# Recurrence in chunks of 16 steps, the GRU 32 steps behind, five chunks in a loop body

### What is the reference?

```python
# layer 0: a network of oscillators, four derivative evaluations (RK4) a step
def _derivative(q, p, drive, coupling, bias):
    i_couple = jnp.tanh(q) @ coupling.T                  # 512 x 512
    dq = q - q ** 3 / 3.0 - p + drive + i_couple + bias
    dp = EPSILON * (q + ALPHA - BETA * p)
    return (dq, dp)
...
# layer 1: a GRU cell per step; its input is layer 0's output of the same step
def cell(h, x):
    gi = x @ W_ih + b_ih                                 # 512 x 1536, needs no h
    gh = h @ W_hh + b_hh                                 # 512 x 1536
    ...
    r = jax.nn.sigmoid(i_r + h_r)
    z = jax.nn.sigmoid(i_z + h_z)
    n = jnp.tanh(i_n + r * h_n)
    h_new = (1.0 - z) * n + z * h
    return (h_new, h_new)
...
x = x + _L0_cond_ref(cond_2048, cond_2048, x, L0_cond_coupling, L0_cond_bias)
x = x + _L1_cond_ref(cond_2048, x, L1_cond_W_ih, L1_cond_W_hh, L1_cond_b_ih, L1_cond_b_hh)
x = x + _L2_cond_ref(...)
x = x + _L3_cond_ref(...)
```

### Which lines change?

CH goes from 8 to 16, and with it LAG from 16 to 32; the number of chunks goes from 64 to 32. Each input product of the gates has 64 columns instead of 32, and 9 of the 144 matmuls stand in each step instead of 18. The loop over chunks 2 to 31 gets a body of five chunks (80 steps) and makes six iterations. With PEEL at 2 the new loop over range(2, PEEL) is empty. `gi` doubles in size, and the loads of the GRU's bias into it go from 8 to 16.

```diff
-CH = 8
+CH = 16
 LAG = 2 * CH
 NCH = T // CH
+PEEL, BODY = 2, 5
...
         chunk(0, True, False, False)
         chunk(1, True, True, False)
         yield
-        with eng.Fori(2, NCH) as c:
+        for c in range(2, PEEL):
             chunk(c, True, True, True)
+        with eng.Fori(0, (NCH - PEEL) // BODY) as n:
+            for c in range(BODY):
+                chunk(n * BODY + (PEEL + c), True, True, True)
         chunk(NCH, False, True, True)
         chunk(NCH + 1, False, False, True)
         yield
```

### What does the profiler show before the change?

One profiled execution on the slowest core, in us unless ns is written; L12 is line 12 of the kernel. 1 busy time (PEld: TensorE's weight loads), 2 busy tenths in 40 slices (PEclk: granted clock), 3 DMA queues, 4 the chain that ended last, 5 costly groups with the idle time before them and its releaser, 6 DMA issues. The chain is left out here.

```text
span 6590.5 us, 323755 instructions
## 1 busy us (share of the span) xinstructions
PE 5654.1 (86%) x135392; PEld 4441.8 (67%) x135392; DVE 3883.8 (59%) x18227; ACT 2550.0 (39%) x12703; POOL 2323.5 (35%) x7530
## 2 busy tenths in 40 slices
PE   4988988988988889889889887667776999999599
PEld 4888888888888888888888886222223555555244
DVE  5655656666656556556656554555653777777633
ACT  2434434444444344344434442333431555555311
POOL 3444444444444444444444442000001333333300
PEclk9999999999999999999999999788886999999799
DMA  2000000000000000000000000000001444443200
GB/s 111 5 4 5 4 4 4 5 4 5 4 5 4 4 5 4 4 4 4 5 4 4 5 4 3 20 20 12 11 17 58 81 84 80 84 84 66 69 13 13
DMA packets 329598, 153.03 MB, mean 23 GB/s; under 512 B 281136, under 2 KB 318000, under 8 KB 327216
## 3 DMA queue, kind: packets, MB, share of 16 engines
q1 hardware_dynamic: 328368, 133.41, 9.0%
HBM read 49.46 MB, written 4.19 MB: 8 GB/s over the span
## 5 line engine op out<-in xcount | busy, mean ns | idle before, releaser
L165 PE MATMUL osc<-tanh_parts,coupling_lo 128*128 128x4 f16 x32768 | 1194.7, 166 | 401.5 <-issue 278.2
L165 PEld LDWEIGHTS osc<-tanh_parts,coupling_lo 128*128 128x128 f16 x32768 | 1048.1, 104 | 452.2 <-issue 359.8
L266 ACT ACTIVATE tanh_parts<-q 128x8 f16<-128x8 f32 x3072 | 527.5, 207 | 1897.6 <-DVE q L436 1897.3
L187 PE MATMUL osc<-tanh_parts,coupling_hi 128*128 128x8 f16 x32768 | 1194.6, 168 | 54.4 <-issue 27.8
L187 PEld LDWEIGHTS osc<-tanh_parts,coupling_hi 128*128 128x128 f16 x32768 | 1044.6, 104 | 95.2 <-DVE tanh_parts L414 45.0
L436 DVE TENSOR_REDUCE q<-osc 128x8 f32<-128x24 f32 x3072 | 483.6, 182 | 829.1 <-PE osc L187 812.3
L198 PE MATMUL gates<-h_parts,w_hh_lo 128*128 128x8 f16 x24576 | 807.5, 168 | 36.6 <-DVE h_parts L367 35.5
L198 PE MATMUL gates<-h_parts,w_hh_hi 128*128 128x8 f16 x24576 | 807.9, 168 | 10.7 <-issue 9.0
L198 PEld LDWEIGHTS gates<-h_parts,w_hh_lo 128*128 128x128 f16 x24576 | 734.6, 104 | 38.9 <-DVE h_parts L367 37.0
L198 PEld LDWEIGHTS gates<-h_parts,w_hh_hi 128*128 128x128 f16 x24576 | 739.3, 104 | 15.0 <-issue 14.8
L290 POOL TENSOR_TENSOR linear_part<-q,coef 128x64 f32<-128x64 f32 (+2 forms) x1536 | 445.7, 290 | 852.2 <-DVE q L436 554.4
(11 more groups left out here) (243 smaller groups left out, 10319.4 us busy)
## 6 DMA issues: line engine op xcount, KB each, us to landing
l_w_head<-in_qkv_w SPq DMA_DIRECT2D x48, 256.0 KB, 3.5
l_stage<-in_w SPq DMA_DIRECT2D x8, 1024.0 KB, 5.3
l_q_stack<-l_more_prob SPq DMA_DIRECT2D x192, 32.0 KB, 1.8
l_k_stack<-l_more_prob SPq DMA_DIRECT2D x192, 32.0 KB, 1.9
l_ada_w<-in_ada_w SPq DMA_DIRECT2D x1, 6144.0 KB, 17.3
x_time_major<-in_x SPq DMA_DIRECT2D x1, 4096.0 KB, 12.4
l_w_head<-in_out_w SPq DMA_DIRECT2D x16, 256.0 KB, 4.6
l_probT<-l_prob_parts SPq DMA_TRANSPOSE x256, 3.1
```

The costliest lines, as they stand in the source:

```text
L165: nc.tensor.matmul(OUT[h][:, 0, col:col + B], C[1][:, k, m * P:(m + 1) * P], TX[s % 2][:, k, 0:B], start=start, stop=False, skip_group_che ...
L187: r = nc.tensor.matmul(OUT[h][:, :, col:col + B], C[0][:, k, m * P:(m + 1) * P], TX[s % 2][:, k, :].rearrange("p (t b) -> p t b", t=2), st ...
L266: nc.scalar.activation(TX[s % 2][:, a:b, 0:B], kcols(q, a, b).rearrange("p (k b) -> p k b", b=B), ACT.Tanh, scale=1 / held).then_inc(c["hi ...
```

### What were the times without the change?

| what | value |
|---|---|
| median of 3 runs | 6552.28 us (6550.01 to 6560.67) |
| the profiled execution's own time | 6592.32 us |
| its span | 6590.5 us |
| first step's start to the last oscillator step's end | 63.3 to 4004.2 us |
| last GRU step's end | 4089.5 us |
| TensorE matmuls, busy over the span | 5654.1 us (86%) |
| VectorE, ScalarE, GpSimd busy | 59%, 39%, 35% |
| fetches of instructions, two queues | 1165 packets with 19.09 MB, 65 with 0.53 MB |

### Faster or slower?

The kernel now needs 2.9% less time.

| | before | after |
|---|---|---|
| median | 6551.81 us (6550.01 to 6560.67, 4 runs) | 6360.91 us (6358.27 to 6363.12, 4 runs) |
| ratio after / before | | 0.9706, 95% interval 0.9689 to 0.9723 |
| the profiled execution's own time | 6592.32 us | 6360.7 us |
| its span | 6590.5 us | 6358.9 us |
| last oscillator step's end | 4004.2 us | 3686.8 us |

The change made the kernel 190.9 us faster. The two traces lie 231.6 us apart, since the profiled execution of the kernel before was 40 us longer than its timed runs and that of the kernel after was not. The last experiment is about these 40 us.

The account below looks back on a forecast made before the run. The recurrence's step chain over TensorE, VectorE and ScalarE, plus jumps back, was taken as the bound. Loop stretch -325, tail +84 and loads +8 give -233 us, 6319 us; with 6 us for stalls 6325 us, range 6300 to 6385.

Parts of the forecast that it names:

- The loop's jumps: Recurrence loop: 61 jumps back cost some 337 us over straight steps; the new loop's 5 cost about 32 us.
- straight-line price: One recurrence step, a closed chain over TensorE, VectorE and ScalarE, without a jump: 7.07 us.
- the sum: Whole kernel: -325 us loop stretch, +84 us tail, +8 us loads, together -233 us, giving 6319 us.
- the time to the oscillator's end: Loop stretch with 16 oscillator steps ahead: 94 + 3395 + 32 = 3521 us, 325 us less.
- The longer lag: Recurrence's ends: 16 more steps of the oscillator alone at 5.89 us, 16 more of the GRU alone at 5.25 us.
- the GRU's tail: After the loop: 16 more steps of the GRU alone add 84 us.
- The input matmuls, 9 a step in place of 18: Gates' input products in each step: fewer matmuls, but not on the step's chain, so no change in time.
- The eight more loads of the bias: Start of the kernel: small loads queued ahead of the coupling's load add 8 us.
- The price of a jump in the new loop: Head of a loop iteration: about 6.4 us over straight steps, 5 jumps back about 32 us.
- small stalls that linger: Long loop body after a jump: an allowance of 6 us in all.
- The rival, that the instruction stream never catches up in a long body: Loop: each of 480 steps pays about 1.1 us, 528 us more, about 6850 us; chance of slower 0.04.

Follow-up runs that it names:

- The last experiment: The kernel before, unchanged, run again for a second trace: 6553.41 us, ratio 0.9996; its profiled execution took 6551.49 us.

### Why was the prediction right, and what it mis-sized?

The forecast was 6325 us, 6300 to 6385, faster; 6360.9 us was measured, 191 us less than the kernel before. The cause it named is the measured one: the jumps back to the loop's head, at which engines stand while their next instructions are fetched. The old loop made 61 of them, the new one 5. With chunks of 8 steps kept and only the loop body made ten chunks long (5 jumps in place of 61), the kernel took 6298.8 us against 6521.2 us beside it, a ratio of 0.966 where the whole change has 0.971.

**The loop's jumps: the term that was mis-sized.** The prediction took 337 us for 61 jumps, 5.5 us each, from one profiled execution (3846.2 us for the loop, less 496 steps at the straight-line price of 7.07 us), and applied it to the timed median. That execution took 6592 us, 40 us more than the timed runs. A second profiled execution of the same kernel took 6551.5 us and had 299 us in the jumps, 4.9 us each; 38 of the 41 us between the two lie in the loop. At 4.9 us, 56 jumps fewer are 274 us and not 308. This is nearly all of the 36 us by which the forecast was too low. Against its own trace the sum comes out, -233 us forecast and -231.6 us between the two spans, but two terms in it offset each other: the time to the oscillator's end shrank by 320 us and not by 325, and the start grew by 3 us and not by 8.

**The longer lag** was put at 16 steps of the oscillator alone (94 us) and 16 of the GRU alone (84 us) in place of 16 joint ones (113 us): 65 us. The full change took 62 us more than the kernel with the long body and chunks of 8 (59.4 us between their traces, in which the loop with the wider chunk is also 8 us shorter and its start 3 us later). In the trace the GRU's tail grew by 84 us, as forecast. So the wider chunk, with its lag, is a cost in this change and not part of the gain.

**The input matmuls, 9 a step in place of 18, were put at nothing.** The first iteration of the new loop, entered without a jump, took 567.8 us for its 80 steps, 7.10 us each against 7.07 before. That was right.

**The eight more loads of the bias** were put at 8 us, which was too much; the row of sixteen loads took 12.1 us against 8.2 for eight, and the first step ended 3.1 us later.

**The price of a jump in the new loop** was put at 6.4 us an iteration, from two iterations of the old loop whose mean over all was 5.5, and 6 us more in all were allowed for small stalls that linger. An iteration after a jump took 572.7 us against 565.9 for straight steps, 6.8 us. The number came out near by luck, for its make-up is another. The prediction read the jump as TensorE's affair, since TensorE alone stood at it (3.34 us and 1.10 us, while VectorE waited 0.35 us for its own issue, and ScalarE and GpSimd not at all). In the new kernel ScalarE, GpSimd and VectorE stand as well, 4.3 to 4.4 us each and all at the same time; TensorE's second stand shrinks to 0.27 us at the first jump; and some 2 us an iteration lie in short stalls at fixed later steps.

**The rival, that the instruction stream never catches up in a long body** and every step pays 1.1 us (6850 us), didn't come. Behind the first step of an iteration the worst step is 0.6 us over a straight one, and most are not over it at all.

**What a jump costs is decided stream by stream.** With chunks of 8, TensorE alone on a body of 80 steps, and the others' loops of eight steps left where they were, the kernel took 6309.8 us (ratio 0.962 to the kernel before beside it): the whole gain. With the same edit and two more chunks of straight code ahead of every loop it took 6497.0 us (ratio 0.996): VectorE, with the same eight steps in its loop, now stood 3.2 us at each of 59 jumps in place of 0.35 us, and the second of the two queues that fetch instructions carried 369 packets in place of 65. With ScalarE, GpSimd and VectorE on the long body and TensorE on the short one it took 6544.0 us (ratio 1.003). Stands and packets together say that VectorE's loop was run from what the engine held at the first place, where the second queue brought not one packet from 272 to 3700 us, and was fetched anew at the second, where it brought 284. TensorE's loop, eight steps with 1936 matmuls and 1936 weight loads, was fetched anew at every jump: the first queue carried 1165 packets with it, and 1065 with the body of 80 steps, though both run the same steps.

The Trainium skill, in "Runtime: NRT & Kernel Launch", section "Instruction fetch mechanics", says that most engines hold 32 KiB of instructions and TensorE 128 KiB, filled in blocks of 16 KiB, and that "a taken branch whose target isn't in the current 2-page window forces a DMA fetch of the target page before execution can continue". By that rule, both stands of VectorE are what one would expect if its loop fits the blocks that are held at one place and reaches beyond them at the other. The trace agrees as to the stand and to the place mattering; where the blocks' borders lie was not measured. On the first instruction queue a packet is 16.4 KB (19.09 MB in 1165), the block that the Trainium skill names; on the second it is half of that, 8.2 KB (0.53 MB in 65), so there the measured size goes before the stated one.

What stays open: why a jump cost 5.5 us in one execution and 4.9 us in another. A third price, from the 24 jumps between a body of 16 steps (6443.8 us) and one of 80 (6360.9 us), is 3.5 us each. It comes from two sets of runs in which the kernel before itself took 6521 and 6552 us, but the loops in the two traces give the same, 3517.2 less 3431.6 us, 3.6 us each. A jump of the body of 16 steps itself cost 4.2 us (122 us over straight steps, 29 jumps); the price of one jump saved is lower, since the long body's jumps stand longer and its later steps stall a little. Why 4.2 us there and 4.9 us or more in the kernel before is not shown.

### What carries over to other kernels?

Where a chain of short steps sits in a loop, subtract straight steps from an iteration before anything else: here the jump was 5.5 us in 62. Make the body longer for the engine whose stream is too long to be held, and look at every other engine's "issue" waits at the new jumps, since moving a short loop can cost as much as a long one. A longer body needs no wider chunk; keep the two apart, for a lag that grows is paid at both ends.

Size such a saving from more than one execution: here the loop with its 61 jumps differed by 38 us between two executions, and the code behind the recurrence by 2.5 us.

### What did the runs show of the hardware?

- In the rows read, a jump back took 3.1 to 4.4 us until the first instruction of a stream that had to be fetched, on TensorE, ScalarE, VectorE and GpSimd alike, and the stands of several engines that jump together overlap.
- The same loop of eight steps on VectorE stands 0.35 us or 3.2 us a jump by where it lies in its stream; at the first place no packet of the second instruction queue fell into it, at the second 284 from 272 to 3700 us.
- The same kernel's median was 6521 us in one set of runs and 6552 and 6557 us in two others; between two traces of it, 38 of 41 us lay in the loop with its 61 jumps.
